# First attention and shared network of a gated cross-attention layer: loads of x in six pieces, routing moved to the head of VectorE's turn, six units of the shared network moved

## The edit

1. x is loaded in six pieces instead of four, each queued just ahead of the pairs that need it; their statistics are taken behind the masked scores of an earlier pair. The weights `wc` get a load and a semaphore of their own, and the copy of the table (`wide_qk`) and the late weights are queued behind the loads of eight pairs instead of three.
2. The constant of the bias, before a matmul of one row by 154 columns in each pair, becomes the bias operand of the copy out of PSUM.
3. The shift is added into X in place by VectorE, instead of by GpSimd into a buffer of its own.
4. Routing stands first in VectorE's turn; the ranks of the third group go to another bank; the scatters come one turn earlier.
5. Six units of 256 rows of the shared network stand in the last turns of the first attention; three chunks of 512 rows stay behind it, and four units in the second attention as before.

```diff
+EARLY = 6
-PIECES = [0, 2, 8, 20, 32]
+PIECES = [0, 2, 4, 8, 12, 20, 32]
...
         rows(2)
         load(2)
         rows(3)
+        load(3)
+        rows(4)
+        load(4)
+        load(5)
+        rows(5)
+        load(6)
+        sp.dma_start(m["wc"][:, :], a["wc"]).then_inc(m["s_wc"], 16)
+        load(7)
         sp.dma_start(m["wide_qk"], ...)
-        for g in range(3, NG):
+        for g in range(8, NG):
             load(g)
...
             nc.tensor.matmul(BIAS, uqB[:, :], ctxT[g % 6][:, :], start=True, stop=False)
-            nc.tensor.matmul(BIAS, ones[0:1, :], c0row[:, :], start=False, stop=False)
...
-            nc.scalar.activation(bias[g % 2][:, :, :]..., BIAS, ACT.Copy).then_inc(s["mk"], 1)
+            nc.scalar.activation(bias[g % 2][:, :, :]..., BIAS, ACT.Identity,
+                                 bias=c0[:, 0:1]).then_inc(s["mk"], 1)
...
+        def unit(j):                                   # TensorE
+            if j < EARLY:
+                if j == 0:
+                    pe.wait_ge(m["s_wc"], 16)
+                for k in range(HC):
+                    units["gate_up"](pe, j, k)
+            if 0 < j <= EARLY:
+                if j == 1:
+                    pe.wait_ge(s["v1"], NG)
+                    pe.wait_ge(f["s_gate"], 1)
+                units["down"](pe, j - 1)
-        written_out(NG, [(norm1_T, 7), (rows_T, 1), (values, 3), (weigh, 4), (keys, 0), (probs_T, 3), (scores, 1), (ranks, 8), (logits, 7)])
+        written_out(NG, [(norm1_T, 7), (rows_T, 1), (values, 3), (weigh, 4), (keys, 0), (probs_T, 3), (scores, 1), (ranks, 8), (logits, 7), (unit, 17)])
...
-        written_out(NG, [(values_1, 3), (norm1, 6), (probs_T, 3), (keys, 0), (normed, 4), (exps, 2), (rows_T, 0), (norm1_T, 6)])
+        written_out(NG, [(unit, 18), (values_1, 3), (norm1, 6), (probs_T, 3), (keys, 0), (normed, 4), (exps, 2), (rows_T, 0), (norm1_T, 6)])
...
+        def shifted(g):                                # VectorE
+            dve.wait_ge(s["xT"], g + 1)
+            x = X[:, pair(g), :]
+            nc.vector.tensor_tensor(x, x, spread(shift), ALU.add).then_inc(s["sh"], 1)
...
             nc.vector.tensor_reduce(nmax[:, pair(g)], sm[g % 2][:, :, :], AX.X, ALU.max, negate=True).then_inc(s["mx"], 1)
+            if g + 2 < NG and piece_of(g + 2) != piece_of(g + 1):
+                stats(piece_of(g + 2))
...
-            nc.vector.tensor_tensor(X[:, pair(g), :], z[u][:, :, :], xb[u][:, :, :], ALU.add).then_inc(s["zg"], 1)
+            x = X[:, pair(g), :]
+            nc.vector.tensor_tensor(x, x, z[u][:, :, :], ALU.add).then_inc(s["zg"], 1)
...
-        written_out(NG, [(values_0, 5), (attend_stats, 6), (residual, 7), (route, 10), (masked, 3), (slots, 10), (mask_bias, 0)])
+        written_out(NG, [(route, 10), (values_0, 5), (shifted, 5), (attend_stats, 6), (residual, 7), (masked, 3), (slots, 10), (mask_bias, 0), (unit, 19)])
...
-        written_out(NG, [(inv_std0, 0), (shifted, 0), (inv_std1, 1), (moved, 5)])
+        written_out(NG, [(inv_std0, 0), (inv_std1, 1), (moved, 4)])
...
-    NC = B * S // 512 - LATER // 2
+    FIRST = EARLY // 2
+    NC = B * S // 512 - LATER // 2 - FIRST
...
-        pe.wait_ge(s_late, 16 * n_late)
+        pe.wait_ge(apart_s["prod"], HC * EARLY)
```

More of the change, by code:

```diff
@@ L61, with batches @@
 DVE_SHARED = {("stats2", 0): (0, 4), ("stats2", 1): (4, 5), ("bias0", 2): (5, 7), ("bias2", 2): (7, 8), ("max1", 2): (8, 9), ("sub1", 2): (9, 10), ("max0", 3): (10, 11), ("mix", 4): (11, 12)}
+def batches(j):
+    first = 2 * j if j < EARLY else B - 2 * LATER + 2 * (j - EARLY)
+    return slice(first, first + 2)
 def piece(n):
@@ L262, in build @@
         s_late = sem("s_late")
+        s_wc = sem("s_wc")
         s_x = [sem(f"s_x{q}") for q in range(len(PIECES) - 1)]
@@ L272, in everything @@
 def everything(nc, sb, sem, sems, bank, a, out, m):
-    f = feed_forward_0(nc, sb, sem, sems, bank, a, m)
-    g = attend_1(nc, sb, sem, sems, bank, out, m, f)
-    h = attend_0(nc, sb, sem, sems, bank, a, m, f)
+    units = shared_units(nc, sb, sems, bank, m)
+    f = feed_forward_0(nc, sb, sem, sems, bank, a, m, units)
+    g = attend_1(nc, sb, sem, sems, bank, out, m, f, units)
+    h = attend_0(nc, sb, sem, sems, bank, a, m, f, units)
     with nc.Block() as block:
@@ L291, in _ @@
             h["pe_program"](pe)
[L292 removed]
+            f["pe_program"](pe, h["s"]["wh"])
             g["pe_program"](pe)
@@ L297, in _ @@
             h["act_program"](act)
-            f["act_program"](act, h["n_late"])
+            f["act_program"](act)
             g["act_program"](act)
@@ L305, in _, with shared_units, attend_0 @@
             g["dve_program"](dve)
-def attend_0(nc, sb, sem, sems, bank, a, m, f):
+def shared_units(nc, sb, sems, bank, m):
+    X, wgs, wus, wds = m["X"], m["wgs"], m["wus"], m["wds"]
+    sg = [sb(f"sg{c}", [128, 512]) for c in range(HC)]
+    hT = [[sb(f"hT{u}{c}", [128, 512]) for c in range(HC)] for u in range(2)]
+    s = sems("h", "hid silu prod down add")
+    own = slice(2 * S, 4 * S)
+    bGU = lambda j: (bank[0], bank[5]) if j < EARLY else (bank[4], bank[6])
+    bDN = lambda j: bank[4] if j < EARLY else bank[7]
+    def gate_up(pe, j, k):
[9 more added lines that the diff above has]
+                last = nc.tensor.matmul(bDN(j)[:, t * 128:t * 128 + 128], hT[j % 2][k][:, 2 * S + t * 128:2 * S + t * 128 + 128],
+                                        wds[:, k, :], start=(k == 0), stop=(k == HC - 1))
+        last.then_inc(s["down"], 1)
+    def silu(act, j, k):
+        act.wait_ge(s["hid"], HC * j + k + 1)
+        wait(act, s["prod"], HC * (j - 1) + k + 1)
+        nc.scalar.activation(sg[k][:, own], bGU(j)[k][:, 0:2 * S], ACT.Silu).then_inc(s["silu"], 1)
+    def product(dve, j, k):
+        dve.wait_ge(s["silu"], HC * j + k + 1)
+        wait(dve, s["down"], j - 1)
+        nc.vector.tensor_tensor(hT[j % 2][k][:, own], sg[k][:, own], bGU(j)[k][:, 2 * S:4 * S], ALU.mult).then_inc(s["prod"], 1)
+    def add(dve, j):
+        dve.wait_ge(s["down"], j + 1)
+        x = X[:, batches(j), :]
+        nc.vector.tensor_tensor(x, x, bDN(j)[:, 0:2 * S].rearrange("p (b d) -> p b d", b=2), ALU.add).then_inc(s["add"], 1)
+    return locals()
+def attend_0(nc, sb, sem, sems, bank, a, m, f, units):
     X, XN, XNT, K1T, V1 = (m[k] for k in ("X", "XN", "XNT", "K1T", "V1"))
@@ L313, in attend_0 @@
     wqT, wkT, cols, wqk, centre, m0, uq, c0 = (m[k] for k in ("wqT", "wkT", "cols", "wqk", "centre", "m0", "uq", "c0"))
-    uqB, bv1B, c0row, wv01, wk1, router = (m[k] for k in ("uqB", "bv1B", "c0row", "wv01", "wk1", "router"))
+    uqB, bv1B, wv01, wk1, router = (m[k] for k in ("uqB", "bv1B", "wv01", "wk1", "router"))
     bv0, gain, shift, gates, tg = (m[k] for k in ("bv0", "gain", "shift", "gates", "tg"))
@@ L326, in attend_0 @@
     halves = lambda t, k: t[:, k * PAIR * S:(k + 1) * PAIR * S].rearrange("p (b s) -> p b s", b=PAIR)
-    xT = [halves(f["hT"][0][u], 0) for u in two]
+    xT = [halves(units["hT"][0][u], 0) for u in two]
     sm = [sb(f"sm{u}", [128, PAIR, SK]) for u in two]
     P = [sb(f"P{u}", [128, PAIR, SK]) for u in two]
-    PT = [halves(f["hT"][1][u], 0)[0:SK] for u in two]
+    PT = [halves(units["hT"][1][u], 0)[0:SK] for u in two]
     st = [sb(f"st{u}", [128, PAIR, 6]) for u in two]
@@ L337, in attend_0 @@
     nr = [sb(f"nr{u}", [128, PAIR]) for u in two]
-    z = [halves(f["sg"][u], 0) for u in two]
-    xb = [halves(f["sg"][u], 1) for u in two]
+    z = [halves(units["sg"][u], 0) for u in two]
     st1 = [sb(f"st1{u}", [128, PAIR, 6]) for u in two]
@@ L393, in sp_program @@
         rows(3)
+        load(3)
[6 more added lines that the diff above has]
+        load(7)
         sp.dma_start(m["wide_qk"], bass.AP(tensor=a["table"].tensor, offset=128,
                                            ap=[[a["table"].shape[1], NH], [-1, 128], [1, SK]])).then_inc(m["s_window"], 16)
-        for g in range(3, NG):
+        for g in range(8, NG):
             load(g)
-            if g - 3 < n_late:
-                sp.dma_start(*late[g - 3]).then_inc(s_late, 16)
-        for dst, src in late[NG - 3:]:
+            sp.dma_start(*late[g - 8]).then_inc(s_late, 16)
+        for dst, src in late[NG - 8:]:
             sp.dma_start(dst, src).then_inc(s_late, 16)
@@ L407, in pe_program @@
         nc.tensor.matmul(bMK[:, D + 1:D + 2], wkT, cols[:, 0:1], start=True, stop=True)
-        nc.tensor.matmul(bMK[0:1, D + 2:D + 3], cols[:, 0:1], cols[:, 1:2], start=True, stop=True)
-        pe.wait_ge(s["cen"], 4)
+        pe.wait_ge(s["cen"], 2)
+        nc.tensor.matmul(bMK[:, D + 2:D + 3], bv1B[:, :], cols[:, 1:2], start=True, stop=True)
+        pe.wait_ge(s["cen"], 5)
         nc.tensor.matmul(bMK[:, 0:D], wkT, wqT, start=True, stop=True)
@@ L485, in ranks @@
             if i == QB // PAIR - 1 and q < NQ - 1:
+                if q == NQ - 2:
+                    pe.wait_ge(s["sm"], NG)
                 ranked(q)
@@ L493, in logits @@
             last.then_inc(s["lg"], 1)
```

(85 more changed lines are left out.)

52 lines of the change are left out of this document (22 added, 30 removed).

## What the kernel has to compute

```python
x = x + tanh(g_xattn[0]) * L0_xattn(layernorm(x), ctx, ctx, mask, ...)   # one head, then a layernorm with gamma, beta
x = x + tanh(g_ffn[0])   * L0_ffn(layernorm(x), ...)
x = x + tanh(g_xattn[1]) * L1_xattn(layernorm(x), ctx, ctx, ...)         # 16 heads
x = x + tanh(g_ffn[1])   * L1_ffn(layernorm(x), ...)

def L0_ffn(x_):                       # 4096 rows of 128, E = 8 experts, H = 256
    idx = argmax(x_ @ router.T)       # the one expert of each row
    y = expert[idx](x_)               # silu(gate) * up, then down
    ys = silu(x_ @ w_gate_s.T) * (x_ @ w_up_s.T) @ w_down_s.T   # the shared network, every row
    return y + ys
```

## The kernel as it stood

| | |
|---|---|
| time, median of three runs | 596.8 us |
| the profiled execution's own time | 593.72 us |
| its span | 591.8 us |
| mean granted TensorE clock | 0.945 |
| busy: TensorE (PE) | 533.3 us, 90% |
| busy: VectorE (DVE) | 398.8 us, 67% |
| busy: GpSimd (POOL) | 365.0 us, 62% |
| busy: ScalarE (ACT) | 340.7 us, 58% |
| DMA moved | 23.80 MB, mean 40 GB/s |

### One profiled run, no edit

How to read it: one execution, slowest core, us unless ns; L and a number is a source line. 1 busy time by engine, 2 the same in 40 slices (tenths; PEclk the granted TensorE clock), 3 DMA queues, 4 the chain that set the end, 5 groups by cost and what they waited for, 6 DMA issues and landing times.

```text
span 591.8 us, 14141 instructions
## 1 busy us (share of the span) xinstructions
PE 533.3 (90%) x3643; PEld 343.4 (58%) x3643; DVE 398.8 (67%) x1178; ACT 340.7 (58%) x997; POOL 365.0 (62%) x758
## 2 busy tenths in 40 slices
PE   4889897369999999889999999999999999999953
PEld 3667676255656665656656565656565656565520
DVE  4566776546534333368888888888888888888731
ACT  2248775532245554388676767676767666676610
POOL 3077666867515555434777777777777777777541
PEclk9998997759999999899999999999999999999965
DMA  8944320003112221000000000000000000000000
GB/s 231 151 139 106 92 60 9 16 31 87 45 45 78 77 77 59 29 10 10 11 20 11 18 9 18 9 18 9 18 9 18 9 18 9 18 9 4 10 10 4
DMA packets 32249, 23.80 MB, mean 40 GB/s; under 512 B 7866, under 2 KB 29762, under 8 KB 32179
## 3 DMA queue, kind: packets, MB, share of 16 engines
q1 hardware_dynamic: 29218, 17.86, 12.5%
q0 software_dynamic: 2272, 4.67, 2.5%
q10 hardware_dynamic: 720, 0.82, 0.5%
HBM read 16.57 MB, written 8.39 MB: 42 GB/s over the span
## 4 chain that ended last, share of the span: by engine, by line
PE 68%; ACT 3%; DMA 2%; DVE 2%; issue 2%; POOL 1%; SPq 0%; POOLq 0%; DVEq 0%; ACTq 0%
PE bank L1237 12%; PE bank L1185 11%; PE bank L1198 8%; PE bank L1176 7%; PE bank L904 4%; PE bank L1172 3%; PE bank L920 2%; PE bank L1209 2%; PE bank L1246 2%; PE bank L857 2%; PE bank L858 2%; PE bank L869 2%; DMA xs<-sorted_x 2%; PE bank L1225 1%; PE bank L1163 1%
## 5 line engine op out<-in xcount | busy, mean ns | idle before, releaser
L1288 ACT ACTIVATE PRT<-bank 77x512 f32<-77x512 f32 x128 | 75.0, 587 | 19.8 <-PE bank L1185 17.7
L1185 PE MATMUL bank<-cst,wgu 128*77 128x128 f32 x512 | 81.1, 281 | 1.0 <-ACT wgu L1280 1.0
L1237 PE MATMUL bank<-w,xn3T 128*128 128x512 f32 x128 | 75.2, 670 | 2.5 <-DVE XN L1445 2.0
L1185 PEld LDWEIGHTS bank<-cst,wgu 128*77 128x77 f32 x512 | 59.5, 150 | 15.5 <-issue 13.9
L1280 ACT ACTIVATE wgu<-wgu,low 128x77 f32<-128x77 f32 x256 | 67.2, 346 | 0.1
L847 POOL DMA_INDIRECT routed<-ys,to x39 | 37.3, 957 | 43.3 <-DVE ys L1049 33.8
L1377 DVE TENSOR_TENSOR wgu<-bank,biasQ 128x616 f32<-128x616 f32 x64 | 51.1, 799 | 10.9 <-PE bank L1176 10.9
L1198 PE MATMUL bank<-PRT,VP 77*32 77x128 f32 x1024 | 56.6, 284 | 0.5 <-ACT PRT L1288 0.5
L1445 DVE TENSOR_TENSOR XN<-bank,OH 128x512 f32<-128x512 f32 x64 | 44.3, 692 | 17.5 <-PE bank L1237 13.1
L1384 DVE TENSOR_REDUCE top<-wgu 128x8 f32<-128x616 f32 x64 | 50.5, 789 | 1.1
L1176 PE MATMUL bank<-KB,QT 32*128 32x308 f32 x256 | 50.4, 470 | 0.0
(11 more groups left out here) (230 smaller groups left out, 1287.9 us busy)
## 6 DMA issues: line engine op xcount, KB each, us to landing
xs<-sorted_x SPq DMA_DIRECT2D x39, 64.5 KB, 1.8
wgu<-in_wgu SPq DMA_DIRECT2D x4, 512.0 KB
y<-routed SPq DMA_DIRECT2D x32, 64.0 KB, 1.8
out<-res SPq DMA_DIRECT2D x32, 64.0 KB, 1.6
X<-in_x SPq DMA_DIRECT2D x2, 768.0 KB, 8.8
ctxT<-in_ctxT SPq DMA_DIRECT2D x16, 77.0 KB, 2.2
mask<-in_mask SPq DMA_DIRECT2D x16, 77.0 KB, 2.4
wdn<-in_wdn SPq DMA_DIRECT2D x2, 512.0 KB
```

The source lines that it names most:

```text
L1185: last = nc.tensor.transpose(bP[c % 2][0:SK, j * 128:j * 128 + 128], SC[u][:, c * HG + j, :], ident)
L1237: nc.tensor.matmul(bF[:, :], xn3T[u][:, :], w2[:, k * HT:(k + 1) * HT, :], start=True, stop=True).then_inc(s["f"], 1)
L1288: nc.scalar.activation(PT[c % 2][:, :], bP[c % 2][0:SK, :], ACT.Copy if c * HG < HH else ACT.Exp).then_inc(s["pTs"], 1)
```

## Forecast, written ahead of the run

First attention taken as a pipeline of in-order engines over 16 pairs, then scatters hiding most of the shared network. Last factor 12 us earlier plus 3.5 is 15.5 us, 596.8 to 581 us; range 571 to 591.

## Measured

New time over old: 0.9852, so faster.

The changed kernel takes 586.5 us (584.73 to 588.27), the kernel before 595.65 us in the same rounds. The ratio is 0.9852 with a 95% interval of 0.9809 to 0.9896: about 9 us or 1.5% faster. Measured once more later the ratio was 0.9873 (0.9828 to 0.9917).

A forecast was written before the change was run, and what follows sets the result against it.

The forecast's parts named there:

- The routing: Middle of the first attention: TensorE waits 10.1 us in three stops for the scan; routing first in VectorE's turn wins 6 us.
- The early units: Drain of the first attention: six units on idle TensorE, last normalization behind two or three of them in order; costs 2 us.
- the strongest way to the other side: Drain: units' products hold VectorE's turns at half clock, turns grow 3 us or more, scatters shift; about 600 us, slower 0.05.
- The chunks taken out: Shared network: three of six chunks go, about 16 us of TensorE, mostly hidden behind scatters; 3 to 4 us over the 12.
- The filling: Start of the first attention: first scores masked near 14 us instead of 21.94; 6 us taken, next pairs still bound by loads.
- The bias constant and GpSimd's addition: Middle of the first attention: dropped bias matmul and GpSimd's addition bring perhaps 2 us; the loop between weighings stays.
- The clock: Ahead of the expert tiles: TensorE idles and may start them at a lower clock; no size given.

## Review

### Why the prediction was right or wrong

Four places are named below, in us from the start of the profiled execution: the masked scores of the last pair on VectorE; the last factor, which is GpSimd's factor for the last pair's normalization; the last scatter; and the first tile, TensorE's first transpose of sorted rows.

**The main cause.** The kernel became about 9 us faster chiefly because the routing step stands at the head of VectorE's turn. With that one entry moved in the kernel before, and nothing else, the ratio is 0.9866, with the whole change 0.9852 and 0.9873; with the entry moved back in the changed kernel it is 0.9970. By these ratios routing first is worth about 8 us, the new loads 2 to 4, and the early units cost about 5; each of these has some 3 us of noise, and they need not add up. TensorE's ranks of eight batches wait for the scan of this step, and everything behind the ranks in TensorE's queue waits too. In the kernel before these were three stops of 10.1 us in all. The scan came late because it stood in VectorE's turn behind statistics and a residual of later pairs: the logits of the third group were ready near 110 us and the reduction over them started at 117.61. With the entry moved alone the stops leave the list of longest waits, the last masked scores come at 92.75 us instead of 102.36, and the last factor at 112.86 instead of 124.65. Of these 11.8 us, 2.7 were there before the first routing step, where the two programs are the same, so they are chance between two executions; 9.1 are left for the entry.

The stops cost more than their own length. In the kernel before the granted clock was 0.53 from 74.0 to 76.6 us and 0.50 from 94.8 to 100.0, both just behind stops of 2.6 us (ends at 71.33 and 94.41); with the entry moved it was 1.00 from 50.6 to 92.75 us. Between the ninth and the last masked scores the same 222 matmuls kept TensorE busy for 36.05 us before and 31.81 us with the entry moved: 4.2 us of the 6.9 us won there, while its waits fell by 2.6. The stops are not all that brings the clock down: in the changed kernel, without them, it was still 0.52 from 64.0 to 66.6 us and 0.50 from 84.8 to 87.4.

**The final time** was forecast as 581 us, 15.5 us down; it fell by about 9. The range held it, and so did the direction. This was in part luck, for two terms were off by much, in opposite directions: the routing gave more than its term and the early units took far more than theirs. In the profiled pair the first tile is 11.2 us earlier, not 15.5, and the last expert matmuls 8.6 us.

**The routing, forecast as 6 us: mis-sized.** Alone it moves the last factor by 9.1 us beyond the chance lead and the time by about 8 us (ratio 0.9866; medians 585.03 against 593.54). The forecast took 6 of the 10.1 us of waits. It counted the stops alone, and not the matmuls behind them, which ran at the lower clock.

**The early units, forecast as a cost of 2 us ("I subtract 2 us"): this step failed.** Without them the changed kernel has its last factor at 108.15 us, with them at 117.40: 9.25 us. From the last masked scores to the last factor it takes 19.7 us without them, and with them 27.2 and, measured again, 30.3. The prediction had the mechanism, in-order queues with the last normalization behind two or three units, and it had it again as the strongest way to the other side (turns longer by 3 us or more), but gave it a fifth of its true weight in the sum. Each unit is a chain: gate and up on TensorE, the activation on ScalarE, the product on VectorE, and only then the next unit's gate and up, since they share their banks. VectorE stood 14.2 us before the products, in seven waits of up to 3.4 us; the first three waits, 8.1 us, were ahead of the last pair's residual, on which the last factor hangs. The chain of waits of the changed kernel, in order of time, shows the first of them (start us, us, what):

```profile
96.60 1.28 ACT L344
97.89 0.39 ACT sg L344
98.31 0.43 DVE hT L349
98.79 1.22 PE bank L329 x2
100.01 0.85 PE bank L330 x2
100.86 0.85 PE bank L329 x2
```

The first 1.28 us are a load of ScalarE's table for the units' activation. L329 and L330 (gate and up) take 0.85 us here, at a granted clock of 0.58 from 98.79 to 102.17 us, and 0.43 us near 119 us, where it was 1.00. With the same units three turns later, behind the last residual, the last factor came at 109.40 us: the place in the queues holds the last pairs up.

**The chunks taken out, forecast as mostly hidden: right.** The prediction allowed 3 to 4 us on top of the shift of the last factor, because the scatters end last. Measured: last factor 7.25 us earlier, first tile 11.2, so 3.95 on top. Of these, 1.26 us are the one scatter fewer behind the last factor (32.30 us from there to the last scatter before, 31.04 after), and 2.69 us are the chunks: from the start of the loads of sorted rows to the first tile it was 4.66 us before, with TensorE's chunks ending last, and 1.97 after. But this hid how bad the trade was. Without the early units the last scatter comes 8.6 us earlier, all six chunks run beside the scatters, and they end at 147.57 us, again some 2.7 us behind the first rows (4.64 us from the start of the loads to the first tile, against 1.97); even so the first tile is 5.9 us earlier than with only three chunks. In time the units cost about 5 us: 0.0095 between the ratios 0.9873 and 0.9778, times 593.54, is 5.6, and from 0.9852 it is 4.4, each with some 3 us of noise either way. With the units later the ratio did not fall below that of the changed kernel (0.9849), since then they end too late.

**The filling, forecast as 6 us: right in size at the last factor.** The first masked scores come 9.4 us earlier. With the loads alone the last factor moves by 5.9 us, the time by 2 to 4 us (ratio 0.9963, medians 588.59 and 592.36). The new order pays part back at once: the masked scores of the fourth, fifth and sixth pair start at 21.50, 28.41 and 35.09 us, two turns of 6.9 and 6.7 us, where the kernel before took 5.1 and 4.8 at the same pairs. Which wait makes them long was not tried.

**The bias constant and GpSimd's addition, forecast as 2 us:** not tried alone. Routing alone (9.1 us) and loads alone (5.9) come to 15.0 at the last factor; all without the units moves it by 16.5. If the parts add up, 1.5 us are left for them, less than the 2.7 us by which two executions of the same instructions differed. So it stays open whether they gave anything.

**The clock, named but given no size in the sum:** it cost some of the gain. Windows of the changed kernel and of the kernel before around the first expert tiles (us, then busy us of PE, PEld, DVE, ACT, POOL with their counts, granted clock, DMA share, GB/s):

```profile
147.50:153.40 5.90, 0.00 (x0) 0.00 (x0) 0.07 (x1) 0.00 (x0) 1.59 (x2) 0.66 0.14 40
153.40:160.00 6.60, 5.86 (x12) 2.99 (x13) 0.97 (x4) 2.04 (x7) 0.00 (x0) 0.53 0.17 40
```
```profile
164.60:171.00 6.40, 5.47 (x24) 2.71 (x22) 2.44 (x8) 2.76 (x10) 0.00 (x0) 1.00 0.10 25
```

After the 9.17 us without work the granted clock is 0.53, near its lower level of 1.2 GHz, and TensorE gets through 12 matmuls in about the time of 24. The Trainium skill says in "TensorE: Matmul & The Clock Gate", in Part 1 on the clock gate, that throttled is the default state and activity releases it. These rows agree with that. The first product of an expert starts at 157.31 us against 167.09, 9.8 us earlier, from a first tile that was 11.2 us earlier, and the last expert matmul at 227.16 against 235.74, 8.6 us earlier. The clock's share of this loss is about 2.4 us: from the first tile to the last expert matmul TensorE was busy for 71.4 us, in the kernel before for 69.0.

### What to carry to other kernels

In a pipeline of in-order engines, put the step that another engine's queue stands before at the head of its turn; here one moved entry was worth about 8 us, and cost nothing. When you price such a stop, look also at the granted clock behind it: here, in the second half of the pairs, the slower matmuls cost 4.2 us and the waits 2.6. Work that fills an idle engine is not free if every link of its chain (activation, product) stands in the queues of the engines that make the critical values: leave it where it overlaps with something else that must be waited for anyway. Here that was the fastest; putting it behind the last of these values freed them (8.0 us at the last factor) but made the work itself end too late. Two sets of banks for its chain were not tried. And before taking work off a stage, look at what else ends there: the six chunks were already almost hidden behind the scatters, so halving them could win 2.7 us at most.

### What the runs showed of the hardware

- TensorE's granted clock was 0.53 in the 6.6 us behind an idle stretch of 9.17 us, and a pair of matmuls L986 took 2.00 us at first and 1.02 later. From the first tile to the last down matmuls TensorE was busy for 70.9 to 71.4 us in the three executions with some 9 us of idling ahead of the stage (the changed kernel twice, and with routing back), and for 68.6 to 69.1 us in the five without: about 2.3 us for the lower clock. The length of the whole stage does not show this by itself: 73.7, 75.9 and 75.4 us with the idling, but 71.1, 71.4, 71.5, 73.4 and 73.6 without, since waits for the loads of sorted rows inside the stage came to between 1.0 and 4.4 us, with the idling or without it.
- Two stops of TensorE of 2.6 us each stood just ahead of stretches at a granted clock of 0.53 and 0.50 in the kernel before. With these stops gone and the same 222 matmuls, the clock was 1.00 throughout and TensorE's busy time 31.81 us instead of 36.05.
- Back-to-back scatters of GpSimd (one batch of 128 rows each) took 0.96 us with 0.30 us between them, 1.26 us each, with few longer ones (1.64 and 1.85 us).
- The switch of ScalarE's table in the drain took 1.28 us, and the next activation started at its end, at 97.89 us. The Trainium skill gives 1283 ns for the load in "ScalarE: Activation LUTs", What ACT_TABLE_LOAD costs, which the trace bears out, and about 1380 ns for a drain with it, of which this trace shows nothing: the load began at 96.60, right behind an activation that ran from 96.21 for 0.37 us.
